# Expert ranks counted while tokens are routed, with the xn scaling on VectorE, and a new order of the attention's side matmuls

### What does this kernel compute?

```python
# x: 32 x 512 x 256 f32 = 16384 tokens (32 chunks of 512, 128 tiles of 128); E = 32 experts, I = 512, 16 heads of 16
def ffn(x):                                   # called twice
    shared_out = silu(x @ sg) * (x @ su) @ sd
    logits = x @ gate_w                       # 256 -> 32
    topk_ids, topk_val = argmax(logits, -1), max(logits, -1)
    xs = x * sigmoid(topk_val)[:, None]
    order = argsort(topk_ids)                 # tokens grouped by expert
    d = ragged_mlp(xs[order], routed_gate_w, routed_up_w, routed_down_w, tokens_per_expert)
    return shared_out + d[argsort(order)]

x = x + 0.5 * ffn(layernorm(x))
x = x + attention(layernorm(x))               # 32 batches of 512 tokens, window |i - j| <= 128, with its own residual
x = x + 0.5 * ffn(layernorm(x))
```

### Which lines change?

The counting of tokens moves into `lead_ffn`: GpSimd keeps a running sum of the one-hot tiles (`add_up`), TensorE makes from it and the one-hot each token's rank among its expert's tokens (`count`), and VectorE picks that rank out (`rank`). The scaling to `xn` moves from GpSimd to VectorE. The stage `places` goes; what is left of it (`first_places`, `places` in eight parts, the tables) is done by VectorE inside `shared_ffn`. In the attention `SLOTS` is reordered so that every step has one "b" job.

```diff
# lead_ffn, GpSimd
-                def scale(i, k):
...
-                    for j in range(J):
-                        last = pool.tensor_scalar(xn[n][:, j, :], x[un][:, j, :], mv[n][:, j, 0:1], rstd[n][:, j:j + 1],
-                                                  ALU.subtract, ALU.mult)
-                    last.then_inc(xn_ok, 1)
+                def root(i, k):
+                    u = side(i, k)
+                    pool.wait_ge(vare_ok, seq(i, k) + 1)
+                    pool.tensor_tensor(rstd[u][:], vare[u][:], neg_half[:], ALU.pow).then_inc(rstd_ok, 1)
+                def add_up(i, k):
+                    pool.wait_ge(oh_ok, seq(i, k) + 1)
                     for j in range(J):
+                        at = J * seq(i, k) + j
+                        pool.wait_ge(sums_ok, at + 1)
+                        pool.tensor_tensor(sums[:, ds(at + 1, 1), :], sums[:, ds(at, 1), :],
+                                           onehot[:, ds(chunk_of(i, k) * J + j, 1), :], ALU.add).then_inc(sums_ok, 1)
# lead_ffn, VectorE
+                def scale(i, k):
+                    n, u, un = seq(i, k), side(i, k), side(i, k, RING)
+                    dve.wait_ge(rstd_ok, n + 1)
+                    if positive(uses(i, k)):
+                        dve.wait_ge(xn_out[u], 16 * uses(i, k))
+                        dve.wait_ge(t_ok, n - 1)
+                    for j in range(J):
+                        last = dve.tensor_scalar(xn[u][:, j, :], x[un][:, j, :], mv[u][:, j, 0:1], rstd[u][:, j:j + 1],
+                                                 ALU.subtract, ALU.mult)
+                    last.then_inc(xn_ok, 1)
+                def rank(i, k, bank):
+                    n, c = seq(i, k), chunk_of(i, k)
+                    dve.wait_ge(rank_ps, n + 1)
+                    dve.tensor_tensor(hit[bank][:], psO[bank][:, J * E:2 * J * E].rearrange("p (j e) -> p j e", j=J),
+                                      onehot[:, ds(c * J, J), :], ALU.mult).then_inc(hit_ok, 1)
+                    dve.wait_ge(hit_ok, n + 1)
+                    dve.tensor_reduce(ranks[:, ds(c * J, J)], hit[bank][:], AX.X, ALU.add).then_inc(ranked, 1)
# lead_ffn, TensorE
+                def count(i, k, bank, beside):
...
+                    pe.wait_ge(sums_ok, J * n + J)
+                    out = psO[bank][:, J * E:2 * J * E].rearrange("p (j e) -> p j e", j=J)
+                    pe.matmul(out, ones_bf[:], sums[:, ds(J * n, J), :], start=True, stop=False)
+                    pe.matmul(out, upper_bf[:], onehot[:, ds(chunk_of(i, k) * J, J), :], start=False,
+                              stop=True).then_inc(rank_ps, 1)
# shared_ffn, VectorE (first_places: six small steps, before the first chunk)
+                def places(n):
+                    ts, u = slice(n * PART, (n + 1) * PART), n % 2
+                    step(dve.tensor_tensor(starts[u][:], tokens.onehot[:, ts, :], start_of[:].unsqueeze(1).broadcast_to([P, PART, E]),
+                                           ALU.mult))
+                    step(dve.tensor_reduce(start[u][:], starts[u][:], AX.X, ALU.add))
+                    dve.tensor_tensor(place[:, ts], tokens.ranks[:, ts], start[u][:], ALU.add).then_inc(place_ok, 1)
+                def place_slot(c, m):
+                    if c < 2 and (c, m) != (0, 0):
+                        places(KI * c + m)
+                    elif (c, m) == (2, 0):
+                        ranks_of_experts()
...
# attention
-        SLOTS = [(0, "a", "m", 1, 0), (0, "b", "x", 0, 1), (0, "b", "x", 1, 1), (1, "b", "c", 3, -1),
-                 (2, "b", "p", 0, 1), (3, "b", "p", 1, 1),
-                 (4, "a", "m", 2, 0), (4, "b", "t", 0, -1), (4, "b", "t", 1, -1), (5, "b", "c", 0, 0),
-                 (6, "b", "o", 0, -1), (7, "b", "o", 1, -1),
-                 (8, "a", "m", 3, 0), (8, "b", "p", 2, 1), (9, "b", "c", 1, 0), (10, "b", "p", 3, 1),
-                 (11, "b", "v", 0, 1), (12, "a", "m", 0, 1), (13, "b", "c", 2, 0), (14, "b", "v", 1, 1)]
+        SLOTS = [(0, "a", "m", 1, 0), (0, "b", "x", 0, 1), (1, "b", "x", 1, 1), (2, "b", "p", 0, 1), (3, "b", "p", 1, 1),
+                 (4, "a", "m", 2, 0), (4, "b", "c", 3, -1), (5, "b", "t", 0, -1), (6, "b", "t", 1, -1), (7, "b", "o", 0, -1),
+                 (8, "a", "m", 3, 0), (8, "b", "o", 1, -1), (9, "b", "c", 0, 0), (10, "b", "p", 2, 1), (11, "b", "p", 3, 1),
+                 (12, "a", "m", 0, 1), (12, "b", "c", 1, 0), (13, "b", "v", 0, 1), (14, "b", "v", 1, 1), (15, "b", "c", 2, 0)]
```

More of the change, by code:

```diff
@@ L8 @@
 from contextlib import ExitStack
+from dataclasses import dataclass
 import concourse.bass as bass
@@ L48, in __init__ @@
         self.HD = self.D // self.H
+@dataclass
+class Tokens:
+    onehot: object
+    top_logit: object
+    ranks: object
+    sums: object
+    tile_run: object
+    run_expert: object
+    run_end: object
+    more_quads: object
 def ds(start, size):
@@ L83, in semaphores, with lead_ffn @@
     return taken
-def lead_ffn(nc, s, tag, x_d, xn_d, y_d, per, lead, gate_w, shared_w, sw_hi, sw_lo, onehot, top_logit, ident, fill):
+def lead_ffn(nc, s, tag, x_d, xn_d, y_d, per, lead, gate_w, shared_w, sw_hi, sw_lo, tokens, ident, ones_bf, upper_bf, fill):
     with ExitStack() as ctx:
@@ L105, in lead_ffn @@
         J, KD, D, KI, I, CH, E = s.J, s.KD, s.D, s.KI, s.I, s.CH, s.E
-        assert per * lead == s.NCH and per in (2, 4) and lead % 2 == 0 and lead >= 8
+        onehot, top_logit, ranks, sums = tokens.onehot, tokens.top_logit, tokens.ranks, tokens.sums
+        assert per * lead == s.NCH and per == KI and lead % 2 == 0 and lead >= 8
         RING = 4
         LAST = lead - 1
-        PER_GROUP = s.PARTS // lead
+        PER_GROUP = (s.PARTS + lead - 1) // lead
+        assert PER_GROUP * (lead - 4) <= s.PARTS
         DOWN_AT = {1: (0, 1), 2: (2, 3)}
@@ L197, in lead_ffn @@
         idx = [sb(f"idx{u}", [P, J]) for u in range(2)]
+        hit = [sb(f"hit{u}", [P, J, E]) for u in range(2)]
         psT = [ps(f"psT{k}", [P, CH]) for k in range(KD)]
@@ L227, in lead_ffn @@
         oh_ok = sem("oh_ok")
+        sums_ok = sem("sums_ok")
+        rank_ps = sem("rank_ps")
+        hit_ok = sem("hit_ok")
+        ranked = sem("ranked")
         g_ps = sem("g_ps")
@@ L312, in _ @@
                     load_added(u, u)
-                pass_on(ZERO, 1)
+                each_group(sp, body)
                 if fill:
-                    for n in range(PER_GROUP * lead, s.PARTS):
-                        clear(n)
                     _, tail, zeros, filled = fill
@@ L487, in _ @@
                 norm(ZERO, 1)
-                route(START, 1)
+                route(START, 1, 0)
                 each_group(dve, body)
[L490 to L494, removed]
+                rank(END, 0, 0)
+                route(END, 2, 0)
+                route(END, 3, 1)
+                rank(END, 2, 1)
+                rank(END, 3, 0)
+                dve.wait_ge(ranked, s.NCH)
             @block.tensor
@@ L500, in bank_free @@
                 def bank_free(bank):
-                    if bank in former:
-                        pe.wait_ge(*former[bank])
+                    for read in former.get(bank, ()):
+                        pe.wait_ge(*read)
                 def turn(i, k):
@@ L512, in turn, with logits @@
                     last.then_inc(t_ok, 1)
-                def logits(i, k):
+                def logits(i, k, bank):
                     pe.wait_ge(xT_ok, seq(i, k) + 1)
-                    bank = lg_bank(i, k)
                     bank_free(bank)
@@ L523, in logits @@
                     last.then_inc(lg_ps, 1)
-                    former[bank] = (lg_ok, seq(i, k) + 1)
+                    former[bank] = [(lg_ok, seq(i, k) + 1)]
+                def count(i, k, bank, beside):
+                    n = seq(i, k)
+                    if not beside:
+                        bank_free(bank)
+                        former[bank] = []
+                    pe.wait_ge(sums_ok, J * n + J)
[3 more added lines that the diff above has]
+                              stop=True).then_inc(rank_ps, 1)
+                    former[bank] = former[bank] + [(hit_ok, n + 1)]
                 def down(i, j):
@@ L538, in down @@
                     last.then_inc(o_ps, 1)
-                    former[bank] = (half_ok, J * c + j + 1)
+                    former[bank] = [(half_ok, J * c + j + 1)]
                 def body(i):
@@ L544, in body @@
                         back = group(i, -1)
[L545 to L548, removed]
+                        before = at_slot(back, -1)
+                        former[0] = [(lg_ok, seq(back, 2) + 1), (hit_ok, seq(back, 0) + 1)]
+                        former[1] = [(lg_ok, seq(back, 1) + 1)] + ([(hit_ok, seq(*before) + 1)] if before else [])
                     pe.wait_ge(lo_ok, c + 1)
@@ L566, in body @@
                             turn(i, m)
-                        at = at_slot(i, m - 1)
+                        bank, at, counted = (m - 1) % 2, at_slot(i, m - 1), at_slot(i, m - 3)
```

(136 more changed lines are left out.)

211 lines of the change are left out of this document (43 added, 168 removed).

### What did one profiled run look like?

The page is one execution under the profiler, slowest core; times in us unless marked ns, Lnnn a source line. Parts: engine busy times, 40 slices in busy tenths (PEclk is TensorE's granted clock), DMA queues, the critical chain, the costliest instruction groups (busy, mean ns, idle before and its releaser), DMA issues. The chain is left out here.

```text
span 4878.0 us, 100485 instructions
## 1 busy us (share of the span) xinstructions
PE 4442.2 (91%) x27994; PEld 3573.9 (73%) x27997; DVE 2716.9 (56%) x8171; ACT 2084.5 (43%) x4288; POOL 2548.3 (52%) x2445
## 2 busy tenths in 40 slices
PE   7959997999996999999999999997959799999998
PEld 6848886888885666666666666666848688888777
DVE  5654442333334777877777777775654333333355
ACT  2325532333332555555555555562325333333322
POOL 7925403455553445544554555547926545644355
PEclk9979998999997999999999999998979899999999
DMA  7737623333333445545554545434527533333277
GB/s 253 239 119 229 202 89 109 118 120 129 125 122 94 143 148 151 151 138 153 145 154 135 156 146 150 147 108 156 173 78 254 179 118 118 131 126 122 72 239 226
DMA packets 531008, 727.69 MB, mean 149 GB/s; under 512 B 43600, under 2 KB 390224, under 8 KB 530768
## 3 DMA queue, kind: packets, MB, share of 16 engines
q1 hardware_dynamic: 478544, 557.25, 37.4%
q0 software_dynamic: 52224, 167.82, 10.3%
HBM read 430.77 MB, written 292.03 MB: 148 GB/s over the span
## 5 line engine op out<-in xcount | busy, mean ns | idle before, releaser
L1998 DVE CUSTOM_DVE_ANT_0 at_masked<-at_psS,at_beyond 128x256 f32<-128x256 f32 (+1 forms) x2048 | 909.2, 485 | 312.2 <-PE at_psS L2119 282.3
L1879 ACT ACTIVATE at_probT<-at_psT 128x384 f32<-128x384 f32 x1024 | 454.4, 491 | 259.1 <-PE at_psT L2137 257.0
L1876 ACT ACTIVATE at_probT<-at_psT 128x512 f32<-128x512 f32 x512 | 305.8, 598 | 448.8 <-PE at_psT L2134 448.8
L2119 PE MATMUL at_psS<-at_k_st,at_q_st 96*128 96x256 f32 (+1 forms) x2048 | 484.2, 319 | 7.1 <-DMA at_q_st<-stack_d 5.3
L1806 POOL TENSOR_SCALAR_AFFINE_SELECT at_probT<-at_probT 128x512 f32<-128x512 f32 x384 | 245.3, 639 | 465.0 <-ACT at_probT L1879 367.9
L2119 PEld LDWEIGHTS at_psS<-at_k_st,at_q_st 96*128 96x128 f32 x2048 | 390.3, 195 | 46.0 <-DVE at_nmax L1998 12.8
L2137 PE MATMUL at_psT<-at_q_st,at_k_st 98*128 98x384 f32 x1024 | 388.9, 381 | 8.0 <-ACT at_probT L1879 4.8
L2149 PE MATMUL at_psC<-at_probT,at_v_col 128*32 128x256 f32 (+1 forms) x4096 | 386.7, 449 | 5.5 <-POOL at_probT L1810 1.7
L1810 POOL TENSOR_SCALAR_AFFINE_SELECT at_probT<-at_probT 128x512 f32<-128x512 f32 x384 | 243.6, 634 | 237.4 <-ACT at_probT L1876 237.4
L2137 PEld LDWEIGHTS at_psT<-at_q_st,at_k_st 98*128 98x128 f32 x1024 | 203.2, 199 | 81.3 <-ACT at_probT L1879 67.0
L2134 PE MATMUL at_psT<-at_q_st,at_k_st 98*128 98x512 f32 x512 | 244.7, 479 | 12.7 <-DMA at_q_st<-at_mT_lo 11.6
(11 more groups left out here) (429 smaller groups left out, 14031.1 us busy)
## 6 DMA issues: line engine op xcount, KB each, us to landing
stack_d<-at_pr_hi SPq DMA_DIRECT2D x128, 512.0 KB, 2.8
at_k_st<-stack_d SPq DMA_DIRECT2D x128, 384.0 KB, 4.3
at_q_st<-stack_d SPq DMA_DIRECT2D x256, 192.0 KB, 4.8
stack_d<-at_pr_lo SPq DMA_DIRECT2D x128, 256.0 KB, 3.1
grouped_d<-zeros SPq DMA_DIRECT2D x20, 1024.0 KB, 7.7
f2e_x<-grouped_d SPq DMA_DIRECT2D x148, 128.0 KB, 2.1
routed_d<-f2e_o SPq DMA_DIRECT2D x148, 128.0 KB, 1.7
f1e_x<-grouped_d SPq DMA_DIRECT2D x144, 128.0 KB, 2.1
```

Source lines behind the costliest of these rows:

```text
L1876: act.activation(probT[t][:, 2 * i:2 * i + 2, 0:2 * P], bank[:].rearrange("p (h q) -> p h q", h=2), ACT.Exp).then_inc(ex_ok, 1)
L1879: act.activation(probT[t][:, i, :], bank[:, 0:3 * P], ACT.Exp).then_inc(ex_ok, 1)
L1998: last = dve.tensor_tensor_reduce(masked[(S_AT[t] + i) % S_BANKS][:, n * 2 * P:n * 2 * P + w].rearrange("p (a c) -> p a c", c=P), psS[(S_A ...
L2119: last = pe.matmul(psS[(S_AT[t] + i) % S_BANKS][:, n * 2 * P:n * 2 * P + w], q_st[g][0:ROWS, head, t * P:(t + 1) * P], k_st[g][0:ROWS, hea ...
```

### How long did it take before?

| | before |
|---|---|
| median of 3 runs | 4886.31 us |
| profiled execution, own time | 4879.54 us |
| its span | 4878.0 us |
| busy share of PE / DVE / ACT / POOL | 91% / 56% / 43% / 52% |
| mean granted TensorE clock | 0.959 |
| PE busy from 300 to 325 us | 1.13 of 25 us |
| PE busy from 3600 to 3650 us | 8.43 of 50 us |
| PE busy from 1340 to 3480 us (attention and its edges) | 1952.13 of 2140 us |

### What did the forecast say?

The prediction took the placing stage to lie on the path that sets the end and TensorE to pace the attention; savings of 92 + 12 + 15 = 119 us gave 4886 - 119 = 4767 us, range 4725 to 4805 us.

### What happened to the run time?

Change in run time: +2.0%.

The changed kernel takes 4984.39 us (median of 4 runs, 4981.12 to 4986.92) against 4886.63 us for the kernel before: ratio 1.0199, 95% interval 1.0181 to 1.0216. It is 98 us slower where 119 us less was forecast.

The account below looks back on a forecast made before the run.

Parts of the forecast that it names:

- Removing the placing stage saves 92 us: Both FFNs: the placing stage, 46.1 us alone between two barriers in each, goes; nearly all of 92 us comes off.
- The lead stages save 12 us together: Lead stages of f1 and f2: moving scalings off GpSimd shrinks TensorE's stalls, about 5 to 8 us saved in each.
- In the attention two waits of TensorE go, tight pairs give most of that back, 15 us saved: Attention: the new order removes waits of 29.7 and 16.2 us, but jobs one step apart return most; 15 us saved.
- The strongest way to end slower is VectorE at its limit, 1 us a batch in the attention: VectorE limits lead stages (40 us lost each) and attention (1 us in 32 batches): about 4906 us; slower given 0.02.

### Why was the prediction wrong?

The prediction was 4767 us, 119 us less than before; measured were 4984.39 us, 98 us more. The step that failed is the attention, put at 15 us saved: it became 186 us longer. The main cause is one dependency there that the prediction did not follow. The new order puts the second output projection of a batch at the end of step 8 instead of step 7. VectorE adds that projection to a residual buffer one step later, and GpSimd, which works in order, must not write the next residual before. It stood for 6.6 us a batch where it had stood for 2.5, with the masks of the next step behind it, and TensorE waited 2.5 us a batch for a mask, after which it worked at 1.2 GHz for 4.8 us on average. With TensorE's jobs left as changed and only GpSimd's residuals moved one step later, the kernel took 4835.91 us, 148 us less.

- **"Removing the placing stage saves 92 us": right.** The placing of the tokens took 46.1 us alone between two barriers in each FFN, and it went. What is left of it inside the shared expert's stages costs little: from their first VectorE result on they and what follows up to the routed stage took 3.9 us more in the first FFN and 2.4 in the second. With the lead stages counted in, the first FFN's front became 46.2 us shorter, the second's 31.2.
- **"The lead stages save 12 us together": wrong in sign, small in size.** The forecast moved the scaling of `xn` from GpSimd (38.6 of 40 us busy) to VectorE. But the rows that it read, 38.6 and 39.9 of 40 us, are the fullest stretch; over the whole stage TensorE was idle 31 us of 271 in the second FFN before, and 38 of 285 after, with 7 us more busy time. Of that idle time 6.6 us now wait for GpSimd's running sum, which the new count needs, and 4.8 us for VectorE. The lead stages took -2.6 and +13.7 us. The first came out even because a wait of GpSimd for a transfer, 11.5 us, is gone, which only the kernels with the old lead stage show. With the old order of the attention kept, the kernel took 4829.07 us, 52 us less than the kernel before beside it: 77 us gained in the FFN stages by the trace, 27 us given back by the attention, which ran longer with the same code.
- **"In the attention two waits of TensorE go, tight pairs give most of that back, 15 us saved": wrong, and this step decides.** The step took two waits, 29.7 and 16.2 us in 1700 us of the trace, for the old order's own. The second, a transpose of context behind a projection on one bank, went, but the same kind came back at other jobs, 30.8 us. In 1600 us the waits between the side matmuls and VectorE, without the one at the turn of the loop, were 40.1 us before (16.2, 13.3 and 10.6) and 39.6 after (30.8, 5.4, 2.7 and 0.7), so spreading the jobs gained nothing there. The first wait was not the order's alone: 27.8 of its 29.7 us stood behind a pause of VectorE at the turn of the loop. Above all the step followed only TensorE's jobs, their banks and their direct readers. It did not ask what GpSimd waits for from those readers. The attention became 186 us longer instead of 15 shorter: 107 us more idle TensorE and 80 us more busy time for the same 11136 matmuls, as the granted clock went from 0.98 to 0.92.
- **A second wait, at the turn of the loop.** The third context transpose now stands in step 15 and is read by VectorE behind the loop's jump back, where VectorE stands for 3.5 to 5.7 us every second batch; TensorE's next job waited 4.0 to 5.3 us for it, where before the change another job had waited 2.1 to 3.1 us behind the same pause, then of 1.9 to 2.9 us. With this transpose put at the end of step 14 alone the kernel took 4943.02 us, 41 us less, and with the output projections one step earlier as well 4841.41 us, 143 us less. The wait for the mask is therefore the main cause: taking it away gave 118 us with the projections earlier and 148 us with GpSimd's residuals later (102 us where the context transpose had been moved already). Moving the context transpose gave 41 us alone and 25 us on top. Even with both moved the kernel was 12 us behind the one with the old order, so nothing measured here speaks for the new order in itself.
- **"The strongest way to end slower is VectorE at its limit, 1 us a batch in the attention": the wrong way and too small.** The attention lost 5.8 us a batch. VectorE's busy time there did not change (1351 against 1353 us), so its load was not the cause; what changed was when its results came.
- **The clock.** In the attention the forecast valued a wait of TensorE at its own length. Here, from 1600 to 3200 us, TensorE was granted 1.2 GHz for 126 us around the 26 waits for the mask, 4.8 us each, and for 104 us around the twelve at the turn of the loop. Before the change it was 38 us in all from 1600 to 3200 us. The longer busy time of the same matmuls made 80 of the 187 us. The Trainium skill, "TensorE: Matmul & The Clock Gate", section "What's actually happening", says that the half clock is the default and that activity lifts it; by that rule idle gaps cost again afterwards, and the trace agrees (granted clock 0.51 in 6 us behind one gap of 2.54 us, 1.00 in the 10 us after).

### What carries over to other kernels?

When a job moves one step later, follow its readers to the second degree: who waits for the reader, and what else stands behind that wait in the same in-order queue. Here GpSimd already stood 2.5 us a batch for that very reader before the change, so any later reading had to push it further. Before a wait is put down to the order of the jobs, look at what the engine that ends it was itself doing: 27.8 us of a wait that the new order was to remove stood behind a pause that it did not touch. And price an idle gap of TensorE at more than its length; where the order of one engine's jobs causes it, moving the waiting work of the other engine by a step may be cheaper than reordering TensorE.

### What was not expected of the hardware?

- VectorE stands still at the jump back of the loop with no wait that the profile shows, 2.2 us on average before, 3.1 us with the same attention between the new FFN stages, 4.3 us after (26.0, 36.9 and 52.0 us in twelve turns), and 3.2 us when only GpSimd's residuals were moved (38.2 us).
- The same attention code, word for word, took 1761.8 us in one kernel and 1788.8 us in another.
- Waits of the same length were answered differently by the clock: behind the 26 waits of 2.5 to 2.6 us in the changed kernel TensorE worked at 1.2 GHz for nothing to 7 us. In the kernel with the old order put back four transposes behind a wait of 3.35 us took 1.11 us, behind one of 3.37 us 0.66 us.
